# Prologues of two attentions: stacks turned amid the maxima, the ones written first, one constant product a chunk

## The chip, the cores and the metric

The kernel runs on one core of one Trainium2 chip. The metric is the device time of one execution in microseconds; of the kernel before, three runs gave 4091.08 in the median (4083.86 to 4094.99). Lower is better.

## The reference, cut to what matters

The program computes eight residual layers on x of shape (4, 1024, 256), each followed by a layer norm. Two of the eight are causal attentions that this change touches. The first, called a2 in the kernel, has 16 heads of 16 columns, each with its own keys:

```
scores = jnp.einsum('bhtd,bhsd->bhts', Qf, Kf) * scale
scores = jnp.where(causal[None, None], scores, jnp.finfo(scores.dtype).min)
attn = jax.nn.softmax(scores, axis=-1)
out = jnp.einsum('bhts,bhsd->bhtd', attn, V)
```

The second, a3, has 8 query heads of 32 columns that share one key head and one value head; its queries and keys are normed and rotated before:

```
scores = jnp.matmul(q, jnp.swapaxes(k, -1, -2)) / jnp.sqrt(jnp.asarray(256.0, x.dtype))
scores = jnp.where(causal, scores, -jnp.inf)
w = jax.nn.softmax(scores, axis=-1)
ctx = jnp.matmul(w, v)
```

The softmax needs the maximum of each row of scores ahead of the exponential, so that it doesn't overflow.

## The kernel before, in words

The batch's four items are worked off one after another: three turns of a loop and a last one written out. In each, the layers follow each other; `attention` (L339) is called for a2 and for a3, which makes eight calls in one execution. The 1024 tokens are eight tiles of 128.

A head goes through these steps. ScalarE casts its queries (and in a2 its keys) to bf16 (`cast_head`, L423). GpSimd works out the remainders and stacks the terms side by side in `Qs` and `Ks`, which hold two heads each (`stack`, L490). TensorE transposes a stack, eight tiles into the PSUM tile `TP` (`turn`, L534), and VectorE copies it into `QT` or `KT` (`untangle`, L773). In a2 a head has one K and one Q stack to turn; in a3 K is turned once for all heads, in two halves, and Q has two halves a head. Then come the maxima: for each of 12 chunks (one to four key tiles of one query tile) TensorE forms rough scores from the first terms, with a second product that masks the diagonal tile (`maxima`, L583), in one of two PSUM banks `S1`, and VectorE reduces it to one maximum a row (L783, the reduction is L788). A bank is used again when the reduction of the chunk two places before is done. VectorE then splits the maxima into three bf16 parts (`split_maxima`, L792), TensorE transposes them into rows 96 to 98 of `TP` (`turn_maxima`, L603), and ScalarE copies them into `QT` (`place_maxima`, L735). There they meet three rows of ones in `KT`, so that the scores' product subtracts the maximum. The scores (L552) go to PSUM, ScalarE takes the exponential, GpSimd masks the diagonal, and TensorE multiplies with the values.

Each engine has its own instruction list, written out in the order of the program; they meet by semaphores alone. The loop over heads runs ahead: while head n's scores are formed, the maxima of head n + 2 and the turning of head n + 3 are done between them. So a prologue has to do, before the loop, the turning of heads 0, 1 and 2 and the maxima of heads 0 and 1. It does one head after the other. `core.busy(bank, n)` (L97) puts n products of a constant with 384 columns on TensorE; nobody reads their result. The prologue has 18 of them at its start, 16 more ahead of head 1 and of head 2, 3 behind each turned part, and 2 behind each chunk of maxima. VectorE writes the rows of ones into `KT` in four memsets in a2 (two behind head 0, two behind head 1) and one in a3 (behind head 1), and TensorE waits for them (`ones_set`) ahead of the loop.

Of the kernel before, what the change touches and what calls it, by code (L numbers as in the profile page):

```python
# [27 lines left out]
P = 128  # L28
# [310 lines left out]
def attention(nc, core, name, QK, V, Y, consts, *, D, NH, q0, k0, kv_of, kper, cap, scale, SV, U):  # L339
# [12 lines left out]
    ROWS = 96  # L352
# [8 lines left out]
    kx = not cap  # L361
    AHEAD = 1 if cap else 3
    chunks = [(qb, a, min(a + 4, qb + 1)) for qb in range(NT) for a in range(0, qb + 1, 4)]
    NC = len(chunks)
    PERG = (2 if kper else 1) * NSUB
    TB0 = 0 if kper else NSUB
    S = lambda n: core.sem(f"{name}_{n}")
# [6 lines left out]
    ones_set, v_set, k_cast, cast, cast_held = S("ones"), S("v_set"), S("k_cast"), S("cast"), S("cast_held")  # L374
# [5 lines left out]
    with ExitStack() as c:  # L380
# [10 lines left out]
        QT = sb("QT", [P, 4, NSUB, T], BF16)  # L391
        KT = sb("KT", [P, 4 if kper else 1, NSUB, T], BF16)
# [12 lines left out]
        Sp = [pb(f"S{i}", [P, SB * 512], F32) for i in range(2)]  # L405
# [17 lines left out]
        def cast_head(eng, copy, i, u, n):  # L423

            if late(n, 2):

                eng.wait_ge(turned, tuses(i, u) - PERG)
                eng.sem_inc(cast_held, 1)
            b = u % 2
            copy(qst[:, b, :, 0:3:2, :], qsrc(i, u).unsqueeze(2).broadcast_to([P, NT, 2, D]))  # L430
            last = copy(qst[:, b, :, 5, :], qsrc(i, u))
            if kper:
                last = cast_k(copy, i, u, b)
            last.then_inc(cast, 1)

        def tuses(i, u):

            return i * (U * PERG) + u * PERG + TB0

# [16 lines left out]
        def late(n, k):  # L456

            return n is None or n >= k
# [5 lines left out]
        with nc.Block() as block:  # L464
# [68 lines left out]
            def _(pe):  # L533
# [9 lines left out]
                def turn_part(i, u, x):  # L543

                    if x == 0:
                        pe.wait_ge(q_stacked, i * U + u + 1)
                    if kper:
                        turn((Ks, Qs)[x][:, u % 2], tuses(i, u) + x, 0)
                    else:
                        turn(Qs[:, u % 2], tuses(i, u) + x, x)  # L550
# [32 lines left out]
                def maxima(i, u, cs):  # L583

                    for ci in cs:
                        qb, a, e = chunks[ci]
                        n = (i * U + u) * NC + ci
                        if ci == 0:
                            pe.wait_ge(untangled, tuses(i, u) + PERG)
                        if not (isinstance(n, int) and n < 2):  # L590
                            pe.wait_ge(mx_taken, n - 1)
                        dst = S1[(u * NC + ci) % 2][:, 0:(e - a) * P]


                        last = nc.tensor.matmul(dst, QT[0:ROWS, u, 0, qb * P:(qb + 1) * P],  # L595
                                                KT[0:ROWS, u if kper else 0, 0, a * P:e * P],
                                                start=True, stop=(e <= qb), skip_group_check=True)
                        if e == qb + 1:
                            last = nc.tensor.matmul(dst[:, (e - a - 1) * P:(e - a) * P], ident[:, :], negq[:, :],  # L599
                                                    start=False, stop=True, skip_group_check=True)  # L600
                        last.then_inc(mx_ready, 1)

                def turn_maxima(i, u):  # L603
                    pe.wait_ge(m_split, i * U + u + 1)
                    if not (isinstance(i, int) and i * U + u < 1):
                        pe.wait_ge(m_placed, i * U + u)
                    for qb in range(NT):
                        last = nc.tensor.transpose(TP[ROWS:ROWS + 3, qb * P:(qb + 1) * P], MS[:, qb, :],
                                                   ident[:, :], tile_position=(0, ROWS))
                    last.then_inc(m_turned, 1)  # L610
# [29 lines left out]
                def turn_out(i, u):  # L640
# [5 lines left out]
                                                   identf[:, :])  # L646
                    last.then_inc(o_turned, 1)

                core.busy(Sp[1], 18)
                if not kper:  # L650
                    pe.wait_ge(k_stacked, 1)
                    for j in range(NSUB):
                        turn(Ks[:, 0], j, j)
                        core.busy(Sp[1], 3)
                for u in range(AHEAD):
                    if u:
                        core.busy(Sp[1], 16)
                    for x in range(2):
                        turn_part(0, u, x)
                        core.busy(Sp[1], 3)  # L660
                    if u == 1:
                        turn_maxima(0, 0)
                    for x in range(NC if u < 2 else 0):
                        maxima(0, u, [x])
                        core.busy(Sp[1], 2)
                pe.wait_ge(ones_set, 2 if cap else KT.shape[1])

                def head(i, u, n):


                    before = (i, u - 1) if u else (i - 1, U - 1)
                    chunk = iter(range(NC))

# [94 lines left out]
            def _(dve):  # L768
# [8 lines left out]
                def untangle_part(i, u, x):  # L777
                    if kper:
                        untangle((KT, QT)[x][:, u, 0, :], tuses(i, u) + x)
                    else:  # L780
                        untangle(QT[:, u, x, :], tuses(i, u) + x)

                def maxima(i, u, cs):  # L783
                    for ci in cs:
                        qb, a, e = chunks[ci]
                        n = (i * U + u) * NC + ci
                        dve.wait_ge(mx_ready, n + 1)
                        nc.vector.tensor_reduce(MX[:, qb, (a // 4):(a // 4) + 1],  # L788
                                                S1[(u * NC + ci) % 2][:, 0:(e - a) * P], AX.X,
                                                ALU.max).then_inc(mx_taken, 1)  # L790
# [37 lines left out]
                                            RC[:, :, :].unsqueeze(3).broadcast_to([P, NSL, NG, D]),  # L828
                                            ALU.mult).then_inc(y_done, 1)
                copy = lambda o, x: nc.vector.tensor_copy(o, x)  # L830
                if cap:
                    cast_head(dve, copy, 0, 0, 0)
                    cast_head(dve, copy, 0, 1, 1)
                if not kper:
                    for j in range(NSUB):
                        untangle(KT[:, 0, j, :], j)
                if cap:
                    nc.vector.memset(QT[ROWS:P, :, :, :], 0.0).then_inc(ones_set, 1)
                    nc.vector.memset(KT[ROWS:P, :, :, :], 0.0).then_inc(ones_set, 1)
                for u in range(AHEAD):  # L840
                    untangle_part(0, u, 0)
                    untangle_part(0, u, 1)
                    if kx and u < 2:
                        maxima(0, u, range(NC))
                        split_maxima(0, u)
                    if kx and u < 2:
                        for x in range(u * KT.shape[1] // 2, (u + 1) * KT.shape[1] // 2):
                            nc.vector.memset(KT[ROWS:ROWS + 3, x, 0, :], 1.0).then_inc(ones_set, 1)

                def head(i, u, n):  # L850
                    before = (i, u - 1) if u else (i - 1, U - 1)
# [209 lines left out]
class CappedAttention:  # L1061


    D, NH, K0, ROWS, GW, NG, NSL, NPB, LAG = 16, 16, 256, 96, 32, 4, 2, 4, 2
# [1887 lines left out]
```

## Time and profile before

| | us |
|---|---|
| median of three runs | 4091.08 |
| the profiled execution, its own time | 4090.05 |
| its span in the trace | 4088.3 |
| TensorE (PE) busy | 3628.5 |
| VectorE (DVE) busy | 2350.7 |
| ScalarE (ACT) busy | 1946.6 |
| GpSimd (POOL) busy | 983.4 |

The mean granted clock of TensorE over the span is 0.969 of its full speed. The first a2 prologue begins at 498.0 us of the span, the first a3 prologue at 737.1; the others follow about 1010 us apart, the last batch's at 3521.3 and 3762.4. Times in the timelines are from the span's start. A busy TensorE in a prologue is for the greater part the constant products (L100).

### The profile page before, as it was taken

Reading aid. Unit: us, or ns where it says so; the run is one execution under the profiler, and the core shown is the slowest. Engines: PE = TensorE matmul, PEld = TensorE weight load, DVE = VectorE, ACT = ScalarE, POOL = GpSimd, SP = SyncE. Lnnn points to the kernel's source line nnn. Section 1 sums busy time; section 2 is a strip of 40 time slices with the busy share of each in tenths; the row PEclk is TensorE's granted clock in tenths of the full one; section 3 lists DMA queues with packets and bytes.
Section 4 is the critical chain, followed back from the end, with each engine's and each line's share of the span. In section 5 each row is a group of like instructions: output and inputs, shape, how many; then the busy total and the mean of one; then the engine's idle time right before and its main releaser. Section 6 shows DMA issues by size and latency. Waiting matters only on the chain. (4 is left out here: it accounts for less than half of the span.)

```text
span 4088.3 us, 84716 instructions
## 1 busy us (share of the span) xinstructions
PE 3628.5 (89%) x32526; PEld 2735.4 (67%) x32526; DVE 2350.7 (57%) x5487; ACT 1946.6 (48%) x3116; POOL 983.4 (24%) x1701
## 2 busy tenths in 40 slices
PE   5789998998979998898897999889899799888998
PEld 3468666776657766676665786567676577656776
DVE  6554586655436458665543645856544355585656
ACT  5952356344664336534566432653456642364421
POOL 4502132313210213221321021422232001242212
PEclk7999999998989999999998999999999899999999
DMA  5620000101212000100221200010021120001012
GB/s 186 238 83 32 6 2 4 52 1 55 82 40 85 24 1 2 53 3 1 71 68 48 93 6 1 2 55 1 1 94 50 42 93 6 1 2 45 2 58 95
DMA packets 59505, 182.55 MB, mean 45 GB/s; under 512 B 8534, under 2 KB 10328, under 8 KB 54520
## 3 DMA queue, kind: packets, MB, share of 16 engines
q1 hardware_dynamic: 59128, 177.43, 12.1%
q8 instruction: 248, 4.06, 0.4%
q14 instruction: 129, 1.06, 0.1%
HBM read 148.44 MB, written 28.97 MB: 43 GB/s over the span
## 5 line engine op out<-in xcount | busy, mean ns | idle before, releaser
L788 DVE TENSOR_REDUCE a_MX<-a_S 128x1 f32<-128x512 f32 (+2 forms) x864 | 445.5, 552 | 68.1 <-PE a_S L599 55.6
L732 ACT ACTIVATE a_P<-a_S 128x1024 f32<-128x1024 f32 (+1 forms) x360 | 333.1, 939 | 290.4 <-PE a_S L572 289.9
L1332 ACT ACTIVATE next_a_P<-next_bank 128x1024 f32<-128x1024 f32 (+1 forms) x240 | 225.3, 939 | 238.9 <-PE next_bank L1260 197.9
L595 PE MATMUL a_S<-a_KT,a_QT 96*128 96x512 bf16 (+2 forms) x864 | 284.8, 332 | 42.3 <-DVE a_MX L788 39.7
L572 PE MATMUL a_S<-a_QT,a_KT 99*128 99x128 bf16 (+6 forms) x1680 | 283.2, 276 | 3.8 <-ACT a_P L732 2.6
L2728 POOL TENSOR_TENSOR h_hl<-h_g,h_hh 128x512 fp32r<-128x512 f32 (+1 forms) x102 | 131.1, 1286 | 451.9 <-DVE h_hh L133 451.9
L1339 ACT ACTIVATE next_a_P<-next_a_P 128x1024 f32<-128x1024 f32 (+1 forms) x240 | 231.4, 966 | 0.0
L635 PE MATMUL a_O<-a_P,a_Vh 128*32 128x128 f32 (+1 forms) x5184 | 224.6, 276 | 4.4 <-POOL a_P L336 3.0
L336 POOL TENSOR_SCALAR_AFFINE_SELECT a_P<-a_P 128x128 f32<-128x128 f32 (+2 forms) x360 | 126.3, 363 | 365.2 <-ACT a_P L732 342.8
L1284 PE MATMUL next_bank<-next_a_P,next_a_Vh 128*32 128x128 f32 x3456 | 150.8, 290 | 55.6 <-ACT next_a_P L1339 39.4
L635 PEld LDWEIGHTS a_O<-a_P,a_Vh 128*32 128x32 f32 (+1 forms) x5184 | 182.0, 118 | 24.2 <-issue 11.4
L572 PEld LDWEIGHTS a_S<-a_QT,a_KT 99*128 99x128 bf16 (+1 forms) x1680 | 134.8, 98 | 78.0 <-issue 16.2
L2776 DVE SCALAR_TENSOR_TENSOR h_g<-h_g,h_pg 128x512 f32<-128x512 f32 (+1 forms) x102 | 70.1, 687 | 190.2 <-ACT h_g L2705 189.8
L595 PEld LDWEIGHTS a_S<-a_KT,a_QT 96*128 96x128 bf16 x864 | 83.4, 97 | 140.4 <-DVE a_MX L788 93.2
L100 PE MATMUL a_S<-h_w0qkv 128*128 128x384 f32 x714 | 171.1, 366 | 3.3 <-PEq L210 2.2
L1538 ACT ACTIVATE c_rs<-c_mv,eps 128x1 f32<-128x1 f32 x168 | 49.4, 294 | 245.3 <-DVE c_mv L1502 242.4
L1260 PE MATMUL next_bank<-next_a_QT,next_a_KT 128*128 128x128 bf16 (+2 forms) x864 | 160.1, 282 | 0.0
L1284 PEld LDWEIGHTS next_bank<-next_a_P,next_a_Vh 128*32 128x32 f32 x3456 | 84.0, 112 | 95.2 <-ACT next_a_P L1339 46.8
L1501 DVE BATCH_NORM_STATS2 c_st<-c_ps 128x6 f32<-128x256 f32 x120 | 51.8, 432 | 147.7 <-PE c_ps L1452 147.7
L100 PEld LDWEIGHTS a_S<-h_w0qkv 128*128 128x128 f32 x714 | 120.1, 190 | 10.6 <-issue 4.7
L599 PE MATMUL a_S<-negqb,ident 128*128 128x128 bf16 x576 | 126.9, 220 | 0.0
L1642 POOL TENSOR_TENSOR f1hl<-f_g,f1hh 128x512 fp32r<-128x512 f32 x48 | 62.0, 1291 | 227.7 <-DVE f1hh L133 227.7
(1155 smaller groups left out, 10389.7 us busy)
## 6 DMA issues: line engine op xcount, KB each, us to landing
h_shares<-gates SPq DMA_DIRECT2D x48, 256.0 KB, 4.4
f3uph<-cut_wup_h SPq DMA_DIRECT2D x12, 768.0 KB, 6.3
f3upl<-cut_wup_l SPq DMA_DIRECT2D x12, 768.0 KB, 7.7
f_w0f<-tern_w0f SPq DMA_DIRECT2D x6, 1024.0 KB, 6.2
f3dnh<-cut_wdn_h SPq DMA_DIRECT2D x15, 384.0 KB, 3.3
f3dnl<-cut_wdn_l SPq DMA_DIRECT2D x15, 384.0 KB, 3.9
X<-in_x SPq DMA_DIRECT2D x8, 512.0 KB, 3.6
out_tokens<-X SPq DMA_DIRECT2D x8, 512.0 KB, 2.6
```

Of the source, the lines that this page charges most:

```text
L100: self.nc.tensor.matmul(bank[:, 0:w.shape[2]], w[:, 0, 0:P], w[:, 1, :], start=True, stop=True, skip_group_check=True)
L572: last = nc.tensor.matmul(dst, KT[0:r, u if kper else 0, j, kb * P:(kb + 1) * P], QT[0:r, u, j, qb * P:(qb + w) * P], start=first, stop=en ...
L595: last = nc.tensor.matmul(dst, QT[0:ROWS, u, 0, qb * P:(qb + 1) * P], KT[0:ROWS, u if kper else 0, 0, a * P:e * P], start=True, stop=(e <= ...
L599: last = nc.tensor.matmul(dst[:, (e - a - 1) * P:(e - a) * P], ident[:, :], negq[:, :], start=False, stop=True, skip_group_check=True)
L635: last = nc.tensor.matmul(O[gr * GW:(gr + 1) * GW, sl * P:(sl + 1) * P], v, p, start=(s == 0 and r == 0), stop=True, skip_group_check=True)
L732: nc.scalar.activation(Pb[(u * NS + s) % NPB][:, 0:w], src[:, 0:w], ACT.Exp, scale=50.0 if cap else scale).then_inc(exp_done, 1)
L788: nc.vector.tensor_reduce(MX[:, qb, (a // 4):(a // 4) + 1], S1[(u * NC + ci) % 2][:, 0:(e - a) * P], AX.X, ALU.max).then_inc(mx_taken, 1)
L1260: last = nc.tensor.matmul(dst, self.KT[:, n // 4 % 2, kb * P:(kb + 1) * P], self.QT[:, n % 2, qb * P:(qb + w) * P], start=True, stop=qb != kb,
L1284: last = nc.tensor.matmul(self.O[gr * self.GW:(gr + 1) * self.GW, sl * P:(sl + 1) * P], self.Vh[:, n // 4 % 2, kb, :], self.Pb[g % self.NP ...
L1332: nc.scalar.activation(self.Pb[g % self.NPB][:, 0:w], self.Sp[g % 2][:, 0:w], ACT.Tanh, scale=0.25 / 50.0).then_inc(self.tanh_done, 1)
L1339: nc.scalar.activation(p, p, ACT.Exp, scale=50.0).then_inc(self.exp_done, 1)
L2728: self.nc.gpsimd.tensor_tensor(self.H[1][k % 2][0:r, j, :], self.G[n % self.SLOTS][0:r, :], f32(self.H[0][k % 2][0:r, j, :]), ALU.subtract ...
```

## The change

It changes the prologue in the instruction lists of TensorE and VectorE, for both attentions; nothing in the loop over heads, on ScalarE, on GpSimd or in the DMAs. `NC` is 12 here, and so is `EARLY`.

TensorE: a chunk of maxima is followed by one constant product instead of two. The 16 ahead of heads 1 and 2 are gone, and the 3 behind head 1's two parts. Head 1's parts are turned behind chunks 3 and 7 of head 0, head 2's first part behind head 0's last chunk, then head 0's maxima are transposed, then come head 1's first six chunks, head 2's second part and head 1's last six chunks.

VectorE: all memsets of ones come first. Then the copies and reductions follow in the order that TensorE now has, head 0's split of the maxima ahead of head 2's first copy, and head 1's split at the end.

```diff
+    EARLY = 12
...
+                def warm_maxima(u, cs):
+                    for x in cs:
+                        maxima(0, u, [x])
+                        core.busy(Sp[1], 1)
+
                 core.busy(Sp[1], 18)
...
-                for u in range(AHEAD):
-                    if u:
-                        core.busy(Sp[1], 16)
-                    for x in range(2):
-                        turn_part(0, u, x)
-                        core.busy(Sp[1], 3)
-                    if u == 1:
-                        turn_maxima(0, 0)
-                    for x in range(NC if u < 2 else 0):
-                        maxima(0, u, [x])
-                        core.busy(Sp[1], 2)
+                for x in range(2):
+                    turn_part(0, 0, x)
+                    core.busy(Sp[1], 3)
+                warm_maxima(0, range(0, 4))
+                turn_part(0, 1, 0)
+                warm_maxima(0, range(4, 8))
+                turn_part(0, 1, 1)
+                warm_maxima(0, range(8, NC))
+                turn_part(0, 2, 0)
+                core.busy(Sp[1], 3)
+                turn_maxima(0, 0)
+                warm_maxima(1, range(0, EARLY // 2))
+                turn_part(0, 2, 1)
+                core.busy(Sp[1], 3)
+                warm_maxima(1, range(EARLY // 2, EARLY))
...
-                if cap:
-                    cast_head(dve, copy, 0, 0, 0)
-                    cast_head(dve, copy, 0, 1, 1)
+                for x in range(KT.shape[1]):
+                    nc.vector.memset(KT[ROWS:ROWS + 3, x, 0, :], 1.0).then_inc(ones_set, 1)
                 if not kper:
                     for j in range(NSUB):
                         untangle(KT[:, 0, j, :], j)
...
-                for u in range(AHEAD):
-                    untangle_part(0, u, 0)
-                    untangle_part(0, u, 1)
-                    if kx and u < 2:
-                        maxima(0, u, range(NC))
-                        split_maxima(0, u)
...
+                untangle_part(0, 0, 0)
+                untangle_part(0, 0, 1)
+                maxima(0, 0, range(0, 4))
+                untangle_part(0, 1, 0)
+                maxima(0, 0, range(4, 8))
+                untangle_part(0, 1, 1)
+                maxima(0, 0, range(8, NC))
+                split_maxima(0, 0)
+                untangle_part(0, 2, 0)
+                maxima(0, 1, range(0, EARLY // 2))
+                untangle_part(0, 2, 1)
+                maxima(0, 1, range(EARLY // 2, EARLY))
+                if EARLY == NC:
+                    split_maxima(0, 1)
```

The branches for `cap` go with the diff; neither attention uses them (both are called with `cap=False`), and the capped attention of the first layer is another class.

## Rows read from the trace of the kernel before

**Rows 1.** The head of the page.

```profile
span 4088.3 us, 84716 instructions
```

**Rows 2.** Busy time by stretch: PE, PEld, DVE, ACT, POOL, clock, DMA share, GB/s.

```profile
498.00:532.00 34.00, 31.07 (x212) 24.39 (x212) 21.79 (x45) 5.57 (x18) 12.13 (x29) 1.00 0.01 1
...
3762.00:3797.00 35.00, 33.31 (x233) 26.03 (x233) 20.20 (x44) 5.49 (x11) 10.72 (x17) 1.00 0.00 1
```

**Rows 3.** Timeline of VectorE, first a2 prologue: start, us, what, [idle before, releaser].

```profile
503.21 0.69 DVE L775 COPY a_KT<-a_TP 96x1024 bf16<-96x1024 bf16 x1 [5.10 <-PE a_TP L539]
...
505.71 0.29 DVE L788 TENSOR_REDUCE a_MX<-a_S 128x1 f32<-128x128 f32 x1 [0.38 <-PE a_S L599]
...
510.62 2.56 DVE L788 TENSOR_REDUCE a_MX<-a_S 128x1 f32<-128x512 f32 x4 [0.15 <-PE a_S L595]
...
513.42 0.18 DVE L799 TENSOR_SCALAR a_MS<-a_M 128x8 bf16<-128x8 f32 x1
...
514.61 0.91 DVE L848 MEMSET a_KT<- 3x1024 bf16 x1 [0.38 <-DVE a_MS L803]
...
532.81 2.64 DVE L788 TENSOR_REDUCE a_MX<-a_S 128x1 f32<-128x128 f32 x5 [0.38 <-PE a_S L599]
```

**Rows 4.** Timeline of TensorE, the same prologue and the loop's start.

```profile
502.45 0.65 PE L539 MATMUL a_TP<-ident,a_Ks 128*96 128x128 bf16 x8 [1.08 <-POOLq L497]
...
505.38 0.23 PE L595 MATMUL a_S<-a_KT,a_QT 96*128 96x128 bf16 x1 [0.20 <-DVE a_QT L775]
...
512.26 3.40 PE L100 MATMUL a_S<-h_w0qkv 128*128 128x384 f32 x18
...
518.53 0.61 PE L608 MATMUL a_TP<-ident,a_MS 128*3 128x128 bf16 x8
...
532.12 0.39 PE L572 MATMUL a_S<-a_QT,a_KT 99*128 99x512 bf16 x1
...
533.16 0.34 PE L595 MATMUL a_S<-a_KT,a_QT 96*128 96x384 bf16 x1
```

**Rows 5.** Busy time by stretch, the loop's first head in a2.

```profile
532.00:541.37 9.37, 8.60 (x112) 5.29 (x111) 8.49 (x17) 8.58 (x15) 4.19 (x11) 1.00 0.01 2
```

**Rows 6.** Timeline of VectorE, first a3 prologue: first reduction, and the loop's first.

```profile
746.65 0.29 DVE L788 TENSOR_REDUCE a_MX<-a_S 128x1 f32<-128x128 f32 x1 [0.38 <-PE a_S L599]
...
772.83 0.29 DVE L788 TENSOR_REDUCE a_MX<-a_S 128x1 f32<-128x128 f32 x1 [0.45 <-PE a_S L599]
```

**Rows 7.** Timeline of GpSimd, first a2 prologue: the end of head 2's stack.

```profile
509.14 0.43 POOL L472 TENSOR_TENSOR a_Qs<-a_RQ,a_Qs 128x128 bf16<-128x128 f32 x1
```

**Rows 8.** Groups of VectorE, 505.3 to 532.8: busy us, mean ns, idle before, releasers.

```profile
L788 DVE TENSOR_REDUCE a_MX<-a_S 128x1 f32<-128x512 f32 x12 | 8.1, 692 | 1.3 <-PE a_S L595 0.9
L848 DVE MEMSET a_KT<- 3x1024 bf16 x4 | 3.6, 912 | 1.1 <-DVE a_MS L803 0.8 <-issue 0.3
L788 DVE TENSOR_REDUCE a_MX<-a_S 128x1 f32<-128x384 f32 x4 | 2.2, 553 | 0.4 <-PE a_S L599 0.4
...
L788 DVE TENSOR_REDUCE a_MX<-a_S 128x1 f32<-128x256 f32 x4 | 1.7, 420 | 0.6 <-PE a_S L599 0.6
...
L788 DVE TENSOR_REDUCE a_MX<-a_S 128x1 f32<-128x128 f32 x4 | 1.1, 286 | 1.0 <-PE a_S L599 1.0
```

**Rows 9.** Timeline of ScalarE, first a2 prologue: the K casts of head 3.

```profile
518.66 0.60 ACT L739 ACTIVATE a_Ks<-a2qk 128x256 bf16<-128x256 f32 x2
```

**Rows 10.** Timeline, loop's first head: a mask of GpSimd, VectorE's split beside it.

```profile
540.79 0.64 POOL L336 TENSOR_SCALAR_AFFINE_SELECT a_P<-a_P 128x512 f32<-128x512 f32 x1 [0.47 <-ACT a_P L732]
540.81 0.65 DVE L799 TENSOR_SCALAR a_MS<-a_M 128x8 bf16<-128x8 f32 x1
```

**Rows 11.** TensorE behind an idle time, timeline; then two stretches by busy time.

```profile
236.17 0.44 PE L1420 MATMUL c_tp<-s_identf,X 128*128 128x128 f32 x2 [1.43 <-ACT X L1516]
...
237.00:238.00 1.00, 1.00 (x5) 0.91 (x4) 0.63 (x2) 0.12 (x1) 0.00 (x0) 0.50 0.00 0
...
500.00:505.00 5.00, 3.65 (x30) 2.87 (x29) 1.05 (x2) 0.59 (x3) 4.01 (x10) 1.00 0.00 0
```

More of the change, by code:

```diff
@@ L836, in _ @@
                         untangle(KT[:, 0, j, :], j)
-                if cap:
-                    nc.vector.memset(QT[ROWS:P, :, :, :], 0.0).then_inc(ones_set, 1)
-                    nc.vector.memset(KT[ROWS:P, :, :, :], 0.0).then_inc(ones_set, 1)
-                for u in range(AHEAD):
-                    untangle_part(0, u, 0)
-                    untangle_part(0, u, 1)
-                    if kx and u < 2:
-                        maxima(0, u, range(NC))
-                        split_maxima(0, u)
-                    if kx and u < 2:
-                        for x in range(u * KT.shape[1] // 2, (u + 1) * KT.shape[1] // 2):
-                            nc.vector.memset(KT[ROWS:ROWS + 3, x, 0, :], 1.0).then_inc(ones_set, 1)
+                untangle_part(0, 0, 0)
[12 more added lines that the diff above has]
+                    split_maxima(0, 1)
                 def head(i, u, n):
```

## The prediction, made before the change was run

> **What bounds the kernel now.** I read the head of the page first: one core, a span of 4088.3 us [rows 1]; no engine is busy for all of it, so the local chain counts. The change touches only the stretch ahead of the first scores of an attention, its prologue. There are eight: four batches, each with a2 (16 heads of 16 columns) and a3 (8 heads of 32). The table by stretch [rows 2] gives the first a2 prologue and the last a3 one; the eight look alike. TensorE is busy 31.07 of 34 us and 33.31 of 35, VectorE 21.79 and 20.20, at a granted clock of 1.00, the higher level (2.4 GHz).
>
> The two timelines of the first a2 prologue, VectorE's [rows 3] and TensorE's [rows 4], show what the end waits for. The first transposes of K start at 502.45, when GpSimd has stacked head 0. The maxima of head 0 start on TensorE at 505.38 and on VectorE at 505.71; their twelve reductions end at 513.18 (510.62 + 2.56), and the splitting of the maxima takes from there to what follows it at 514.61. TensorE meanwhile runs 18 constant products from 512.26 (3.40 us) before it turns head 1, waits for the untangling copies, and begins head 1's maxima only after their transposes at 518.53. The same pattern follows for head 1 and the turning of head 2. The first scores stand at 532.12, and VectorE's first reduction of the head loop (head 2's first chunk) at 532.81.
>
> From there on the loop's first head runs on VectorE: 8.49 of 9.37 us [rows 5]. TensorE's third maxima chunk of the loop (533.16 [rows 4]) comes just after the first reduction has given its bank back. So what a prologue is worth is read between two reductions: 505.71 to 532.81 in a2, 27.10 us, and 746.65 to 772.83 in a3, 26.18 us [rows 3, 6]. In both, VectorE works some 20 us or less; the rest is waiting for a TensorE that runs constant products.
>
> **The change, part by part.** *Constant products.* Before, 18 + 3 + 3 + 24 + 16 + 3 + 3 + 24 + 16 + 3 + 3 = 116 stand in a prologue (a3 has 6 more, untouched). After: 18 + 6 + 12 + 3 + 6 + 3 + 6 = 54. 62 go. At 3.40 us for 18 [rows 4] one is 0.19 us, so 11.7 us of TensorE's queue. That is the ceiling of what these can give, not the forecast, since VectorE then becomes what TensorE waits for.
>
> *Turning amid the maxima.* Head 1's K and Q (in a3 the two halves of Q) are turned after chunks 3 and 7 of head 0, head 2's around head 0's last chunk and head 1's sixth. Nothing is added: as many transposes and copies, as many reductions. What goes is the empty time of VectorE while TensorE transposes. What the moved transposes need is there: head 2's stack ends at 509.57 (509.14 + 0.43, [rows 7]), and it is now turned at about 513.6. TP's rows 96 to 98, for the maxima, aren't those of the copies.
>
> *Ones first.* Four memsets of a2 (one in a3) move ahead of the first copy. VectorE stands idle there for 5.10 us, from 498.11 to 503.21 [rows 3]. The four took 3.6 us with 1.1 us idle before them [rows 8], 4.7 in all: they end by 502.8. Cost nothing; if that cover went, 0 to 4.7 us in a2. In the old place they cost VectorE 2.1 us a head, but most of that lay beside TensorE's constants.
>
> *The new chain of VectorE*, from first reduction to the loop's first:
> - 24 reductions: 8.1 + 2.2 + 1.7 + 1.1 = 13.1 us [rows 8].
> - 4 untangling copies of 0.69 [rows 3]: 2.8 us. The fifth and sixth stand ahead of it as before.
> - 2 splits, each 1.4 us (513.18 to 514.61): 2.8 us.
> - Waits that stay. A bank is given back when its reduction ends, and the next product but one needs 0.23 us for one tile and 0.34 for three [rows 4], some 0.1 more with the mask behind it and as much for the hand-over (estimates). Behind a 512-wide reduction (0.69) that fits; behind the short ones (0.29, 0.42) some 0.1 to 0.2 us is left, 0.4 us a head, against the 3.3 us idle (1.3 + 0.4 + 0.6 + 1.0) that the four widths have before them now [rows 8]. Each copy waits some 0.1 us for its transposes, and the first chunk of head 1 some 0.1 us, because the maxima's transposes (0.61 us [rows 4]) stand before it, mostly beside a copy. Together 1.2 us, bounds 0.5 and 3.5.
>
> Sum 19.9 us. Walked through from 505.71: chunks 0 to 3 to 507.8, copy to 508.5, chunks 4 to 7 to 510.8, copy to 511.5, the last four to 514.1, split to 515.5, copy to 516.2, six chunks of head 1 to 519.3, copy to 520.1, six to 524.0, split to 525.4, which is 19.7. TensorE's own stream between the same points is its 27.1 less 11.7, about 15, so VectorE is the longer one. Gains: a2 27.1 - 19.9 = 7.2, a3 26.2 - 19.9 = 6.3.
>
> *What is late next.* Split of head 0, near 514.1 to 515.1, now meets GpSimd. Head 1's turning, which frees the stack buffer, ends at about 510.8 instead of 518.0, ScalarE casts head 3 then (two pairs of 0.6 us, the second in [rows 9]), and GpSimd stacks it from about 512.2 to 515.1, in operations of 0.43 us [rows 7]. In the loop the same split's second operation took 0.65 us, against 0.18 in the prologue [rows 3], while GpSimd's mask ran for 0.64 [rows 10]. I take 0.5 us in a2 (between 0 and 1.5) and nothing in a3, where the stack should be over before. That leaves a2 at 6.7.
>
> The Trainium skill, SBUF — State Buffer (section Who interferes with whom), has a rule for such a pair: VectorE copies and scalar operations in a two-port mode, or with two SBUF inputs, hold the port pair shared with GpSimd for a whole instruction. By the same section a memset has nothing to contend with, so it would leave the moved ones free; the row of the trace agrees on the split, and no row shows a memset of 0.91 us beside GpSimd's reading.
>
> *The first scores* could start at about 523.1, 9 us earlier: head 1's last product has its bank when the reduction two before it ends, at about 522.7, and the scores need only head 0's placed maxima. But the second chunk of the loop needs the bank of head 1's last reduction, and the third the loop's first reduction, which stands behind head 1's split on VectorE. The last 1.7 us or so of the lead thus turn into a new wait of TensorE in the loop's first head. ScalarE has its table loaded sooner; it isn't the one waited for.
>
> *Total.* 4 x (6.7 + 6.3) = 52 us. The profiled execution took 4090.05 us, 1.75 over its span; less 52 it is 4038.0. The median of the three runs is 4091.08, 1.0 above it: about 4039. I say 4038.
>
> **The rivals.**
>
> *Clock dips in the prologue, less gain.* With fewer constants TensorE stands idle up to about 1 us several times, behind VectorE's reductions, copies and splits. At 236.17 it had been idle 1.43 us after a busy stretch, and in the microsecond from 237 the granted clock was 0.50, 1.2 GHz [rows 11]. Against it: between 500 and 505 it was busy only 3.65 of 5, with a wait of 1.08 us in it, and kept 1.00 [rows 4, 11]; the new prologue still has about (31.07 - 11.7) of (34 - 7), 72%, as much. A dip of a few us doubles constants and products (a chunk from about 0.45 to 0.9 us, against some 0.6 for VectorE, both estimates from [rows 4, 8]), 1.5 us each; one in every prologue costs 12: 4050.
> The Trainium skill, TensorE: Matmul & The Clock Gate (section A second HAM failure mode: psum-queue depth-cycling), states that short idle times between groups, as a kernel cycles through PSUM banks, let the clock swing between its two levels. By that rule this rival comes true; in the prologues and the loop of this trace it hasn't.
>
> *Memsets block GpSimd.* If a memset and GpSimd's stacking excluded each other, up to 4 x 0.91 = 3.6 us would go before the first transposes in a2, 0.9 in a3: 4 x 4.5 = 18, giving 4056. No row has the two side by side.
>
> *More than forecast.* If the loop keeps the lead of the scores (9.0 us in a2, about 8.0 in a3), it is 68: 4022. Against it: VectorE's 8.49 of 9.37.
>
> *It doesn't bring what it says.* The loop's first heads take up the lead, since a buffer or GpSimd holds them: about 4088. Against it: head 3 is stacked 7 us sooner too.
>
> *Slower.* The lower clock holds through a whole prologue and its first head. TensorE's 15 us become 30, with the splits' waits (2.8) 33 against 27.1 now: 6 us lost each, 8.60 us of products in the first head twice as long not counted. 8 x 6 = 48, less what sides recover: about 4125. It decides from where the lower clock covers over some 12 us of a prologue (15 + 12 = 27).
>
> **How the numbers follow.** Forecast 0.64, dips 0.13, memsets 0.06, more than forecast 0.11, nothing 0.03, slower 0.03. The forecast's own bounds: waits 0.5 to 3.5 us and contention 0 to 1.5 over eight prologues, 4030 to 4060, most of it in the lower half. The range of 4024 to 4054 leaves out the far part of "more", of the memsets, and the two last. A measurement of this kernel tells about 0.3% from no change, 12 us: faster 0.94, same 0.03, slower 0.03.
>
> **What would show it.** In the profile after: first reduction to the loop's first near 20.4 us in a2 and 19.9 in a3; constants 54 and 60 a prologue; VectorE the named releaser of TensorE's maxima; the memsets over before the first copy, the second operation of head 0's split longer than 0.18 in a2; granted clock 1.00 over the prologues; a TensorE wait of 1 to 2 us in the loop's first head. The forecast is wrong if the clock falls, if VectorE still waits 3 us or more in a prologue, or if the loop's first head grows by as much as the prologue shrinks.

## The result, and the profile after

The changed kernel takes 4031.39 us in the median of four runs (4029.2 to 4035.48), the kernel before 4087.47 in the runs beside it: a ratio of 0.9862, 95% interval 0.9843 to 0.9881, some 56 us. The forecast was 4038.0, with 4024 to 4054 as its range. The profiled execution took 4035.48 us; the head of its page and the busy time of its engines:

```profile
span 4033.4 us, 83610 instructions
...
PE 3545.3 (88%) x31924; PEld 2664.2 (66%) x32030; DVE 2348.2 (58%) x5487; ACT 1948.1 (48%) x3116; POOL 983.3 (24%) x1701
```

The span is 54.9 us shorter than in [rows 1]. TensorE's busy time fell by 83 us, VectorE's by 2.5: nothing was saved on VectorE, it was only filled up.

Busy time by stretch, as in [rows 2] and [rows 5] (columns as there): as long a stretch from the start of the first a2 prologue and of the last a3 one, and the stretch behind the first. In the first, the loop has been running for its last 7 us:

```profile
502.00:536.00 34.00, 27.40 (x208) 18.32 (x208) 28.17 (x58) 13.30 (x28) 15.52 (x38) 1.00 0.01 1
536.00:545.37 9.37, 8.63 (x133) 5.81 (x131) 8.38 (x20) 6.08 (x10) 3.10 (x9) 1.00 0.01 3
3716.00:3751.00 35.00, 30.58 (x243) 21.14 (x241) 25.93 (x55) 11.80 (x18) 13.64 (x23) 1.00 0.00 0
```

The reader is to see two things: in 34 us VectorE now does 28.2 us of work instead of 21.8, the loop's part included, and the clock is still 1.00 in all three.

VectorE's timeline of the first a2 prologue, for [rows 3]:

```profile
502.79 0.07 DVE L781 MEMSET a_MX<- 128x16 f32 x1 [18.45 <-PEq L210]
503.13 0.91 DVE L842 MEMSET a_KT<- 3x1024 bf16 x1 [0.27 <-DVE a_MX L781]
...
506.36 0.91 DVE L842 MEMSET a_KT<- 3x1024 bf16 x1 [0.16 <-issue]
507.89 0.69 DVE L785 COPY a_KT<-a_TP 96x1024 bf16<-96x1024 bf16 x1 [0.62 <-PE a_TP L540]
...
510.39 2.09 DVE L798 TENSOR_REDUCE a_MX<-a_S 128x1 f32<-128x128 f32 x4 [0.38 <-PE a_S L600]
512.47 0.69 DVE L785 COPY a_KT<-a_TP 96x1024 bf16<-96x1024 bf16 x1
...
518.36 0.17 DVE L806 TENSOR_REDUCE a_M<-a_MX 128x8 f32<-128x16 f32 x1
518.57 0.18 DVE L809 TENSOR_SCALAR a_MS<-a_M 128x8 bf16<-128x8 f32 x1
518.78 0.26 DVE L810 SCALAR_TENSOR_TENSOR a_M<-a_M,a_MS 128x8 f32<-128x8 f32 x1
519.08 0.18 DVE L812 CAST a_MS<-a_M 128x8 bf16<-128x8 f32 x1
519.29 0.27 DVE L813 TENSOR_TENSOR a_MS<-a_M,a_MS 128x8 bf16<-128x8 f32 x1
519.71 0.69 DVE L785 COPY a_KT<-a_TP 96x1024 bf16<-96x1024 bf16 x1
...
523.70 0.69 DVE L785 COPY a_QT<-a_TP 96x1024 bf16<-96x1024 bf16 x1 [0.27 <-PE a_TP L540]
...
528.18 0.17 DVE L806 TENSOR_REDUCE a_M<-a_MX 128x8 f32<-128x16 f32 x1
...
529.33 0.62 DVE L798 TENSOR_REDUCE a_MX<-a_S 128x1 f32<-128x128 f32 x2
```

From the first reduction (510.39) to the loop's first (529.33) it is 18.94 us, 27.10 before. Between the two, no wait of VectorE longer than 0.29 is left. The ones end at 507.27 (506.36 + 0.91), before the copy at 507.89, which waits for TensorE as it did before.

TensorE's timeline, for [rows 4]:

```profile
507.21 0.65 PE L540 MATMUL a_TP<-ident,a_Ks 128*96 128x128 bf16 x8 [1.07 <-POOLq L498]
...
513.81 0.39 PE L596 MATMUL a_S<-a_KT,a_QT 96*128 96x512 bf16 x1 [0.63 <-DVE a_MX L798]
...
519.68 0.61 PE L609 MATMUL a_TP<-ident,a_MS 128*3 128x128 bf16 x8 [0.90 <-DVEq L814]
...
527.42 0.39 PE L573 MATMUL a_S<-a_QT,a_KT 99*128 99x512 bf16 x1
...
529.68 0.34 PE L596 MATMUL a_S<-a_KT,a_QT 96*128 96x384 bf16 x1 [1.13 <-DVE a_MX L798]
```

TensorE waits for VectorE's reductions and for its split. The first scores stand 24.63 us behind the prologue's start (527.42 less 502.79), 34.1 before; 1.13 us of that lead is a new wait at 529.68.

Read off the timelines of all eight attentions, from the start of one to its last reciprocal (us; where one number stands, the four of a kind agree within 0.6):

| kernel | a2 | a3 | first reduction to the loop's first, a2 / a3 |
|---|---|---|---|
| before | 192.6 | 132.1 | 27.1 / 26.2 |
| changed | 184.4 | 124.6 | 18.9 / 18.8 |
| order_only | 191.5 | 132.0 | 26.2 / 26.2 |
| constants_only | 194.0 | 128.5 to 130.1 | 28.4 / 22.6 |
| chunk_constants_only | 191.2 | 130.3 | 25.8 / 24.4 |
| ones_back | 191.3 to 193.4 | 129.5 | 24.0 to 26.1 / 21.2 |
| ones_back_covered | 191.4 | 127.4 | 26.0 / 21.4 |
| two_a_chunk | 186.4 | 126.5 | 20.9 / 20.7 |
| no_constants | 188.8 to 189.8 | 129.6 to 131.2 | 21.0 / 20.8 |
| short_reductions | 181.9 | 122.1 | 16.5 / 16.3 |
| rope_cover | 184.2 | 124.6 | 18.9 / 18.8 |
| improved | 182.9 to 184.9 | 123.6 | 19.4 / 18.8 |

The eight attentions gained 63.6 us, some 8.8 more than the span. The rest went elsewhere: 7.4 us in the four stretches from the end of a2 to the start of a3 (before 46.5, 48.0, 48.0, 47.9 us; after 49.5, 49.4, 49.4, 49.5), 4.75 ahead of the first a2, where both kernels have the same code (the others measured below begin it between 497.4 and 501 us, this one at 502.8), less 3.3 that the remaining stretches were shorter. The prologues' part alone, between the two reductions, is 4 x (8.16 + 7.42) = 62.3 us.

### The profile page after: what moved, and what is told of

It is laid out like the page before. It is cut to its first block and busy times, and to the rows that moved or that the text cites. A ratio compares the mean times of both kernels' runs of the same rounds, so it can differ in the third digit from the quotient of the medians.

```text
span 4033.4 us, 83610 instructions
## 1 busy us (share of the span) xinstructions
PE 3545.3 (88%) x31924; PEld 2664.2 (66%) x32030; DVE 2348.2 (58%) x5487; ACT 1948.1 (48%) x3116; POOL 983.3 (24%) x1701
## 5 line engine op out<-in xcount | busy, mean ns | idle before, releaser
L573 PEld LDWEIGHTS a_S<-a_QT,a_KT 99*128 99x128 bf16 (+1 forms) x1680 | 134.9, 98 | 77.8 <-issue 15.5
L1549 ACT ACTIVATE c_rs<-c_mv,eps 128x1 f32<-128x1 f32 x168 | 49.4, 294 | 245.6 <-DVE c_mv L1513 242.4
L1271 PE MATMUL next_bank<-next_a_QT,next_a_KT 128*128 128x128 bf16 (+3 forms) x774 | 134.1, 269 | 0.0
L1271 PEld LDWEIGHTS next_bank<-next_a_QT,next_a_KT 128*128 128x128 bf16 x864 | 73.4, 100 | 62.7 <-issue 37.4
L2654 PE MATMUL h_pg<-XTh,f3uph 128*128 128x512 f32 x204 | 92.9, 455 | 22.7 <-DVE h_g L2787 16.7
```

What stands on the lines that cost most here:

```text
L573: last = nc.tensor.matmul(dst, KT[0:r, u if kper else 0, j, kb * P:(kb + 1) * P], QT[0:r, u, j, qb * P:(qb + w) * P], start=first, stop=en ...
L1271: last = nc.tensor.matmul(dst, self.KT[:, n // 4 % 2, kb * P:(kb + 1) * P], self.QT[:, n % 2, qb * P:(qb + w) * P], start=True, stop=qb != kb,
L2654: last = nc.tensor.matmul((self.pg, self.pu)[side][:, :], w, x, start=(q == 0), stop=(q == len(mms) - 1))
```

## Experiments

**Each part alone.** The new order, ones first, with all 116 constants (two a chunk, and the 16 and 3 put back ahead of and behind the turned parts of heads 1 and 2):

```diff
                     for x in cs:
                         maxima(0, u, [x])
-                        core.busy(Sp[1], 1)
+                        core.busy(Sp[1], 2)
...
                 warm_maxima(0, range(0, 4))
+                core.busy(Sp[1], 16)
                 turn_part(0, 1, 0)
+                core.busy(Sp[1], 3)
                 warm_maxima(0, range(4, 8))
                 turn_part(0, 1, 1)
+                core.busy(Sp[1], 3)
                 warm_maxima(0, range(8, NC))
+                core.busy(Sp[1], 16)
                 turn_part(0, 2, 0)
```

> The changed kernel's order of turning, copies, maxima and memsets, but with all 116 constant products of before: 2 a chunk, 16 ahead of the first parts of heads 1 and 2, 3 behind every turned part. Theory: TensorE's stream sets the prologue, as before the change, less its waits for copies: 27.1 to about 25.3 in a2 and 26.2 to about 24.5 in a3, some 14 in all: about 4073. Order alone and constants alone then give less than half of the 56 us; each needs the other. Rival: the order is the whole gain, about 4031.

4088.3 us, ratio 1.0004 (0.9995 to 1.0014). The order alone gives nothing, where 14 us were expected: the stretch shrank by 0.9 us in a2 and not at all in a3, instead of by 1.8 and 1.7. Its TensorE has the same list to get through, and the timeline of VectorE in it shows the copies waiting for it:

```profile
510.89 0.69 DVE L789 COPY a_KT<-a_TP 96x1024 bf16<-96x1024 bf16 x1 [2.94 <-PE a_TP L540]
...
520.60 0.69 DVE L789 COPY a_KT<-a_TP 96x1024 bf16<-96x1024 bf16 x1 [1.81 <-PE a_TP L540]
```

The kernel before with 56 constants fewer, in its old order:

```diff
-                    if u:
-                        core.busy(Sp[1], 16)
...
-                        core.busy(Sp[1], 2)
+                        core.busy(Sp[1], 1)
```

> The kernel before with fewer constant products alone: none of the 16 ahead of heads 1 and 2, 1 a chunk instead of 2; order of turning and memsets as before. Theory: the order is what keeps VectorE waiting (split, memsets, copy, transposes, copy one behind the other), so this gives some 1.2 us in a2 (27.1 to about 25.9) and 2.6 in a3 (26.2 to about 23.6), 15 in all: about 4073. Rival: the constants are the whole gain, about 4031.

4085.63 us, ratio 0.9994 (0.9984 to 1.0003): nothing clear of noise, where 15 us were expected. In a3 the stretch is shorter by more than the theory had (22.6 against 23.6), but an a2 is even 1.3 us longer. TensorE's timeline and the table by stretch of this kernel:

```profile
518.51 0.67 PE L539 MATMUL a_TP<-ident,a_Qs 128*96 128x128 bf16 x8 [3.73 <-DVE a_KT L773]
518.97 1.29 PE L100 MATMUL a_S<-h_w0qkv 128*128 128x384 f32 x3
520.18 1.01 PE L608 MATMUL a_TP<-ident,a_MS 128*3 128x128 bf16 x8
```

```profile
516.00:518.00 2.00, 0.00 (x0) 0.00 (x0) 1.81 (x3) 0.00 (x0) 0.00 (x0) 1.00 0.00 0
518.00:520.00 2.00, 1.49 (x11) 1.24 (x11) 1.14 (x2) 0.69 (x3) 0.00 (x0) 0.75 0.00 0
520.00:522.00 2.00, 2.00 (x14) 1.34 (x14) 0.29 (x1) 1.20 (x3) 1.25 (x3) 0.50 0.00 0
```

Behind a wait of 3.73 us (split, two memsets, a copy) the granted clock falls to 0.50, 1.2 GHz: eight transposes take 1.01 instead of 0.61 us, three constants 1.29 instead of 0.77. In the old order the 16 constants ahead of head 1 thus covered this wait and kept the clock up; in the changed order TensorE's wait for the same split is 0.90 us (519.68 above).

Of these constants only the 24 behind the chunks, the 16 staying:

```diff
-                        core.busy(Sp[1], 2)
+                        core.busy(Sp[1], 1)
```

> The kernel before with one constant product a chunk of the prologues' maxima instead of two; its order, the 16 constants ahead of heads 1 and 2 and the ones stay. It takes 24 of the 62 constants that the change takes, the ones beside VectorE's reductions, and leaves those that cover TensorE's waits. Theory (VectorE's reductions set the pace of a head's maxima, and the clock stays at its higher level while the 16 cover the waits): twelve reductions of a head take 6.55 of the 7.51 us from its first to its split, so at most about 0.5 us a head goes, 1 us a prologue, 8 us in all: the loop's first reduction comes 26 us after the first in a2 (27.1 before), head 0's reductions keep 7.0 to 7.5, clock 1.00: 4077 to 4085. Rival A (a constant costs its 0.19 us wherever it stands): 24 x 0.19 x 8 = 36 us, 4049. Rival B (fewer constants let the clock fall, as without the 16): the stretch grows by a microsecond or more in a2, 4085 to 4095.

4078.45 us, ratio 0.9974 (0.9963 to 0.9984), 11 us less, at a clock of 1.00 throughout the first a2 prologue. The theory had 8; head 0's maxima take 6.85 us instead of 7.51, in a2 1.3 us go from the stretch and in a3 1.8. Rival A (36 us) falls: beside reductions a constant isn't worth its 0.19 us. Taken alone, this part brings 11 of the 56 us of the change.

**The constants in the new order.** Two a chunk instead of one, nothing else:

```diff
-                        core.busy(Sp[1], 1)
+                        core.busy(Sp[1], 2)
```

> The changed kernel with 2 constant products behind each of the 24 chunks of a prologue instead of 1. Theory (after the change VectorE sets the prologue): TensorE's step a chunk grows by 0.16 us to 0.52 to 0.68, about VectorE's own 0.58 in the mean, so the stretch from first reduction to the loop's first grows from 18.9 us to about 20, 9 us in all eight: about 4040. Rival (TensorE's stream sets it): 24 x 0.16 = 3.9 us each, 31 in all: about 4062.

4038.0 us, ratio 0.9878 (0.9862 to 0.9895), an interval that overlaps the changed kernel's. The stretches show more than the total does: each is 1.93 us longer, 15.4 us over eight, where 1.1 each were expected and the 24 constants are 4.5 us of TensorE's list. In the profiled execution some 9 us came back between a2 and a3, where both kernels have the same code. None at all:

```diff
-                core.busy(Sp[1], 18)
...
-                        core.busy(Sp[1], 1)
...
-                core.busy(Sp[1], 3)
```

> The changed kernel without any constant product in its prologues. Theory: VectorE's chain is what it was, so nothing is gained from the shorter TensorE stream, but TensorE is idle for 4.4 us at the start and some 40% of the rest; the clock falls to 0.50 for part of the prologue, and a chunk's products then take longer than a reduction: 2 to 5 us lost a prologue, 16 to 40 in all: 4047 to 4071. Rival (constants only take time): 0.5 us gained a prologue, about 4027, clock at 1.00.

4068.67 us, ratio 0.9957 (0.994 to 0.9973). By stretch, first a2 prologue:

```profile
505.00:510.00 5.00, 3.37 (x23) 1.98 (x21) 2.30 (x5) 1.12 (x4) 3.64 (x10) 0.50 0.00 0
510.00:515.00 5.00, 4.26 (x27) 2.88 (x25) 4.18 (x9) 0.55 (x3) 1.95 (x5) 0.50 0.02 3
```

The next four rows, to 535, read 0.50 as well. The remaining constants, 54 a prologue and 60 in a3, are worth 37 us. The stretch itself is only 2.1 us longer, since without constants TensorE's list is short; the rest lies in the start (first reduction 8.56 us after it, 7.60 in the changed kernel) and in the loop's first head. It is no test of the rival "slower", which reckoned 33 us for a stretch at half the clock with its constants in it.

**What sets the new prologue.** The reductions of the prologues over 128 columns whatever the chunk's width (part of each maximum is left out, so the exponential is no longer safe from overflow):

```diff
-                                                S1[(u * NC + ci) % 2][:, 0:(e - a) * P], AX.X,
+                                                S1[(u * NC + ci) % 2][:, 0:cols or (e - a) * P], AX.X,
```

> The changed kernel, in whose prologues VectorE reduces only the first 128 columns of each chunk of maxima (the rest of a chunk's maximum is left out). VectorE's 24 reductions shrink from 13.1 us to some 6.5. Theory (VectorE sets the prologue): it shrinks until TensorE's stream sets it, which is the 17.4 us from first maxima to first scores less its waits of some 3.5: 18.9 to about 15.5, 27 us in all: about 4004. Rival (TensorE's stream sets it already): within 5 us of 4031.

4004.79 us (two runs), ratio 0.9804 (0.9784 to 0.9824). The stretch falls from 18.9 to 16.5 us, so VectorE's reductions were the bound. What is left is set by TensorE in part: VectorE waits 3.9 us for its products and transposes in the first a2 stretch, 1.1 in the changed kernel. The total came out as expected, the stretch didn't: 15.5 was expected, and the eight gave some 20 us instead of 27. In the profiled execution 5.4 us more came ahead of the first a2, in code that didn't change.

**The ones.** Back at their old places, two behind each split in a2, one behind head 1's in a3:

```diff
-                for x in range(KT.shape[1]):
-                    nc.vector.memset(KT[ROWS:ROWS + 3, x, 0, :], 1.0).then_inc(ones_set, 1)
...
                 split_maxima(0, 0)
+                write_ones(0)
...
                     split_maxima(0, 1)
+                write_ones(1)
```

> The changed kernel with the memsets of ones at their old places, behind each head's split (two and two in a2, one behind head 1's in a3). Theory: VectorE is now the longer one, so they cost what they take, 1.07 us each: 4.3 us in a2, 1.1 in a3, 22 in all: about 4053. Rival: they lie beside TensorE's work as in the kernel before, within 4 us of 4031.

4079.22 us, ratio 0.9979 (0.9969 to 0.9989). Both theories missed: it costs 48 us. TensorE's timeline and the clock of the first a2:

```profile
520.83 0.34 PE L596 MATMUL a_S<-a_KT,a_QT 96*128 96x384 bf16 x1 [1.75 <-DVE a_MX L798]
...
532.69 0.39 PE L573 MATMUL a_S<-a_QT,a_KT 99*128 99x512 bf16 x1 [4.04 <-DVE a_KT L843]
```

```profile
522.00:524.00 2.00, 1.91 (x14) 1.50 (x14) 1.34 (x4) 0.00 (x0) 0.00 (x0) 0.73 0.00 0
524.00:526.00 2.00, 2.00 (x8) 1.22 (x7) 1.17 (x2) 1.97 (x5) 0.00 (x0) 0.50 0.03 8
...
532.00:534.00 2.00, 1.31 (x8) 0.79 (x9) 1.05 (x3) 0.45 (x1) 0.00 (x0) 0.79 0.00 0
534.00:536.00 2.00, 2.00 (x8) 0.77 (x6) 1.55 (x3) 0.89 (x2) 0.29 (x1) 0.50 0.00 0
```

The memsets of an a2 are 3.6 us, with their waits some 5, and their delay makes TensorE wait 1.75 and 4.04 us; in this batch the clock falls behind both. In the second and third batch it kept 1.00 behind the first wait and fell only with the second. The second batch:

```profile
1524.31 0.34 PE L596 MATMUL a_S<-a_KT,a_QT 96*128 96x384 bf16 x1 [1.76 <-DVE a_MX L798]
```

```profile
1526.00:1528.00 2.00, 1.99 (x19) 1.58 (x19) 1.62 (x4) 0.91 (x4) 0.00 (x0) 1.00 0.04 8
```

What the first wait's fall costs shows between the batches: the stretch from first reduction to the loop's first is 24.0 us in the second and third, 24.9 in the first, with 3.4 us at 1.2 GHz behind that wait, and 26.1 in the fourth, with 6.8. To part the cost of the clock from the rest, 22 constants were put ahead of TensorE's wait for the ones:

```diff
                 warm_maxima(1, range(EARLY // 2, EARLY))
+                core.busy(Sp[1], 22)
                 pe.wait_ge(ones_set, 2 if cap else KT.shape[1])
```

> The kernel with the memsets at their old places, plus 22 constant products (some 3.8 us) ahead of TensorE's wait for the ones. Without them that wait is 4.04 us in a2, the granted clock falls to 0.50 behind it, and the loop's first head takes 13.1 to 13.9 us between two splits instead of 8.95; all in all 48 us were lost where VectorE's own memsets explain 22. Theory (clock): with the wait filled the clock stays at 1.00, the first head is back near 9.2 us in a2 and 9.5 in a3, and some 25 to 30 us come back: about 4052. Rival (the late start itself, as GpSimd, ScalarE or a buffer then come late): the constants bring nothing, about 4079.

4070.8 us, ratio 0.9964 (0.9949 to 0.9978), 8 us of the 25 to 30 expected. The cover held the clock at 1.00 where it stood (528:534), and a3 is 2.1 us shorter for it. In a2 the first wait, which it doesn't cover, took the clock down in all four batches, and the fall began within the wait (1.75 us, ending at 518.18):

```profile
516.00:518.00 2.00, 0.43 (x4) 0.17 (x1) 1.81 (x4) 0.61 (x1) 0.00 (x0) 0.78 0.00 0
518.00:520.00 2.00, 1.82 (x6) 0.98 (x6) 1.20 (x4) 0.00 (x0) 0.00 (x0) 0.50 0.00 0
```

So the clock is shown to fall in both kernels, and part of the 48 us to be its, 2.1 us in each a3 and 0.9 to 2.1 in two of the four a2; what the fall behind the second wait costs in a2 is not separated.

**Two kernels built on the change.** Ahead of a3 the constants beside the norm and rotation were shared out anew, 83 instead of 75:

```diff
-                core.busy(spare, 12)
+                core.busy(spare, 26)
                 pe.wait_ge(ss_done, 1)
-                core.busy(spare, 54)
+                core.busy(spare, 42)
                 pe.wait_ge(scaled, 1)
-                core.busy(spare, 9)
+                core.busy(spare, 15)
```

> The changed kernel with other numbers of constants in the norm and rotation ahead of a3: 26, 42 and 15 instead of 12, 54 and 9. In the changed kernel TensorE waits 2.1 us for the sums, the granted clock then is 0.70 over the next 5 us, and its 63 products end at 736.4, later than GpSimd (734.7); the time from a2's end to a3's start was 49.4 us in all four batches, against 46.5 to 48.0 before. Theory: no wait, no fall there, GpSimd sets the end: 1.5 us less in each batch, 6 in all: about 4025; what stays above 46.5 comes from the fall in the projection ahead of it. Rival (the stage isn't set by TensorE): within 2 us of 4031.

4020.86 us, ratio 0.9848 (0.9832 to 0.9864). In the changed kernel TensorE waits 2.10 us and its 63 constants then take 12.76 us, 11.22 in the first such stretch before; with the new shares there is no wait of that length. Two rows of TensorE's timeline and the stretch by busy time, in the changed kernel; then the stretch in this one:

```profile
719.15 2.35 PE L100 MATMUL r_spare<-h_w0qkv 128*128 128x384 f32 x12 [1.15 <-PEq L210]
723.60 12.76 PE L100 MATMUL r_spare<-h_w0qkv 128*128 128x384 f32 x63 [2.10 <-DVE r_rms L308]
```

```profile
724.00:730.00 6.00, 6.00 (x28) 6.00 (x27) 5.93 (x7) 0.00 (x0) 2.40 (x1) 0.72 0.20 76
```

```profile
724.00:730.00 6.00, 5.63 (x33) 5.31 (x32) 5.60 (x5) 0.00 (x0) 1.84 (x1) 1.00 0.01 2
```

From a2's end to a3's start it takes 48.1, 48.1, 48.1 and 46.6 us there, against 49.4 in the changed kernel. Against the changed kernel it is 10.5 us by the medians, 6 by the ratios (0.0014 of 4087); their intervals overlap. So the gain that was expected, 6 us, isn't shown: without a fall the stretch takes 46.5 us with the old shares too, and two_a_chunk, which has them, took 46.5, 46.5, 48.0 and 47.9.

On top of that, the first turned parts go to two banks by turns, and a2's K is turned as soon as it is stacked:

```diff
+        TW = [TP, S1[0][:, :].bitcast(BF16)]
...
+                    if early and kper and x == 0:
+                        pe.wait_ge(k_stacked, 1)
...
-                        last = nc.tensor.transpose(TP[0:ROWS, t * P:(t + 1) * P],
+                        last = nc.tensor.transpose(to[0:ROWS, t * P:(t + 1) * P],
```

> The changed kernel with the constants ahead of a3 shared out anew (as in rope_cover, 26, 42 and 15 in the norm and rotation) and with a shorter start of each prologue: TensorE turns the first head's K in a2 as soon as K is stacked, and the first turned parts go by turns to two PSUM banks, the turning one and the first bank of the maxima, so that each is transposed while the one before is copied. Theory (what a prologue still waits for ahead of its first reduction is the chain transposes, copy, transposes, copy): the first reduction comes about 1.4 us sooner in a2 (6.2 us after the start instead of 7.6) and 1.3 in a3 (8.1 instead of 9.4); the stretches from there stay 18.9 and 18.8: 8 x 1.35 = 11 us under rope_cover, about 4010. Rival (the first reduction comes sooner, but GpSimd's stacking of heads 1 and 2 is then late, and the stretch grows by what the start gives): 4021, the stretches near 20.3. Rival (TensorE idles longer in the start and the clock falls in the first chunks): above 4021.

4015.34 us, ratio 0.9818 (0.9805 to 0.9832), an interval that lies wholly below the changed kernel's 0.9843 to 0.9881. The first reduction comes 6.26 us after the start in a2 (7.60), 8.44 in a3 (9.41). Over rope_cover it is 5.5 us by the medians and 12 by the ratios, where 11 were expected; the eight attentions of the profiled executions differ by 4.9. In a2 the stretch grew by 0.45, since head 1's stack is now late, and the ones end just as the copy begins. VectorE's timeline of this kernel, then TensorE's:

```profile
501.89 0.91 DVE L851 MEMSET a_KT<- 3x1024 bf16 x1 [0.16 <-issue]
502.83 0.69 DVE L794 COPY a_KT<-a_TP 96x1024 bf16<-96x1024 bf16 x1
```

```profile
506.42 0.65 PE L545 MATMUL a_TP<-ident,a_Ks 128*96 128x128 bf16 x8 [0.25 <-POOLq L501]
...
524.31 0.48 PE L603 MATMUL a_S<-a_KT,a_QT 96*128 96x384 bf16 x1 [1.14 <-DVE a_MX L807]
524.58 0.31 PE L607 MATMUL a_S<-negqb,ident 128*128 128x128 bf16 x1
```

The last two rows show more: in two of the four a2 the wait of 1.14 us in the loop's first head is followed by a fall of the clock (the mask's product takes 0.31 us, 0.22 before), and that head takes 10.4 us instead of 8.95.

## Why the prediction was right, and where it was not

*VectorE as the new bound: right.* The walk from reduction to reduction came out almost as written: head 0's part 7.97 us (8.4 forecast), head 1's 8.47 (519.71 to 528.18; 8.5 forecast). short_reductions shows the bound, order_only that TensorE's constants were it before, two_a_chunk that one more a chunk brings part of it back.

*The splits and their contention: two terms too large.* The sum had 2 x 1.4 us and 0.5 for the meeting with GpSimd in a2, 3.3 together. Measured are 1.35 (518.36 to 519.71) and 1.15 (528.18 to 529.33), 2.5. The 1.4 was read up to the memset behind the split, which had its own 0.38 us of idle time ahead of it; the copy that stands there now follows 0.25 sooner. The contention is 0.2: L810 and L813 take 0.26 and 0.27 instead of 0.17, and each ends with the operation of GpSimd beside it (ends at 519.03 and 519.54), which forms head 3's remainders:

```profile
518.63 0.40 POOL L472 CAST a_Qs<-a_RQ 128x256 bf16<-128x256 f32 x1
519.11 0.43 POOL L473 TENSOR_TENSOR a_Qs<-a_RQ,a_Qs 128x128 bf16<-128x128 f32 x1
```

L809, forecast as the one to suffer, keeps its 0.18, but it began at 518.57, just ahead of the cast. Where it begins beside a GpSimd operation it is held: in short_reductions, which has the same split at another moment, it takes 0.46 in three of the four batches and the whole split 1.78 us (511.62 to 513.40), 0.63 over the undisturbed one. VectorE's line, then GpSimd's:

```profile
511.82 0.46 DVE L809 TENSOR_SCALAR a_MS<-a_M 128x8 bf16<-128x8 f32 x1
```

```profile
511.81 0.43 POOL L480 TENSOR_TENSOR a_Ks<-a_RQ,a_Ks 128x128 bf16<-128x128 f32 x1
```

So the mechanism and the 0.5 were sound, and that only 0.2 was lost is luck of the moment. In a3, without GpSimd, the same split takes 1.15. The Trainium skill, SBUF — State Buffer (Who interferes with whom), says that an instruction of VectorE with two inputs in SBUF contends with GpSimd's reading; the trace of the changed kernel agrees, the two that lengthen there are those two, by 0.1 us each.

The other 0.4 lies in head 0's part: back to back, operations overlap in the trace. Its last four reductions, three of 512 columns and one of 384, take 2.45 us from the first's start to the last's end, where their durations add up to 2.59. The two explain 1.2 of the 1.3 us between the walk with its 0.5 (20.2) and the 18.9 of a2; the sum had 20.4. In a3 it is 18.8 against 19.7 by the walk and 19.9 by the sum. The gains are 8.16 and 7.42 us instead of 6.7 and 6.3, 62 us and not 52 from the prologues.

*The end of the sum: a step that missed.* It had nothing outside the prologues. There some 8.8 us of the profiled execution's gain were lost, in code that is the same in both kernels; 7.4 of them between a2 and a3, in steps of 1.5 us. Each step is a stretch of some 3 us at half the clock. The kernel before has none in its first batch and one in each other; the changed kernel has two in each, one behind or within the wait of 2.10 us and one behind the wait of 2.04 us or, in the second and third batch, already right behind a2's end. The waits are the same in both kernels ([rows 1] to [rows 11] hold none of that stretch, it wasn't read). The lengths of 46.5, 48.0 and 49.5 us turn up in other mixtures wherever the code there is the same: two_a_chunk 46.5, 46.5, 48.0, 47.9, order_only 49.5, 48.0, 49.4, 49.4. Of the 4.75 us ahead of the first a2, 2.4 come with a stretch of 6.8 us at half the clock at 410 us, which the kernel before doesn't have. That the clock makes these losses is shown; that the change causes them isn't, and why the clock falls behind one wait and not behind another stays open. So it is luck that the forecast of 4038 came within 3 us of the profiled execution's 4035.48: two misses, of some 10 us each, had opposite signs. The median, 4031.39, is 6.6 below it.

*Memsets hidden: right*, and worth more than priced. The bound "0 to 4.7 us in a2 if the cover went" was too low: ones_back costs 7 to 9 us in an a2 and 4.9 in an a3, since the clock goes too. Beside GpSimd's stacking the moved memsets take 0.91 us as before, and the first transposes, which wait for GpSimd, begin 4.42 us after the prologue's start (507.21), 4.41 before: the rival "memsets block GpSimd" is out.

*Clock dips, the rival at 0.13:* not in the prologues, which show 1.00. It is real one step off: in the loop's first head of improved, in ones_back, in constants_only and between a2 and a3.

*TensorE's new wait in the loop's first head:* forecast 1 to 2 us, measured 1.13, and the lead of the scores, 9.4 us, was kept but for that. The gain of the eight attentions, 63.6 us, is thus nearer to the 68 of the rival "more than forecast" than to 52; but that rival had no such wait, and the surplus comes from the shorter splits and reductions.

*What the prediction didn't see* is that its two parts need each other. It priced the constants as a ceiling and the order as the empty time of VectorE; alone they give 0 (order_only), 2 (constants_only) and 11 us (the chunks' share). Together they give 56: without the order the removed constants lay over TensorE's waits of 3.7 us, and their removal costs the clock; without the removal the order has VectorE waiting for a TensorE that runs constants.

## What to carry to other kernels

Products that only keep the clock up are to be judged by what they lie beside: where they cover a wait of some microseconds they can be worth more than they cost, and between products that wait for another engine's short operations anyway they are the bound. Take out those that cover a long wait only together with the reordering that removes it, and try the parts alone before pricing the sum. Small serial work such as constant rows belongs where its engine stands idle, because its delay on another engine costs not only its own time but possibly that engine's clock.

## What the hardware showed

Waits of TensorE of 3.73 us (constants_only, two in each a2) all came with a fall of the granted clock to 0.50. One of 1.75 us (ones_back) did in two of four batches, and in ones_back_covered the same wait did in all four. One of 1.13 us never did (changed kernel), and one of 1.14 us in improved did in two of four. The length of the wait alone therefore doesn't decide. The Trainium skill, TensorE: Matmul & The Clock Gate (A second HAM failure mode: psum-queue depth-cycling), tells of another kernel that short idle times between groups of products let the clock swing; in the new prologue, with waits of 0.52, 0.63 and 0.90 us between its groups, the trace doesn't agree, the clock being 1.00 throughout; in improved's first head it does in two of the four batches.

A small operation of VectorE can be held by one of GpSimd: 128x8 operations that take 0.17 or 0.18 us alone took 0.26 to 0.27 (changed kernel) and 0.46 (short_reductions), and ended within 0.04 us of GpSimd's operation beside them. The price depends on where in GpSimd's sequence they begin.
